# Mixtures of experts in an eight-part kernel: order of the first expert's masked parts, of the keys' projection and of the router

## The edit

In the first mixture the first expert's masked high part is formed as soon as the high part is there, ahead of the subtraction that gives the low part, and the low one after it, in two instructions in place of one; TensorE runs the first expert's eight matmuls that need only the high part, then its four on the low part. The semaphore counts nine per sequence in place of eight. The last quarter of the keys' projection moves from behind the four transposes to ahead of them. In the last mixture the router's product moves from ahead of the way down to behind its first block.

```diff
--- before.py
+++ after.py
@@ -986,11 +986,13 @@
                     dve.tensor_tensor(og[:, :, :], o_ps[:, :].rearrange("p (h k) -> p h k", k=MD),
                                       scale_o[:, :].unsqueeze(2).to_broadcast([128, MH, MD]), ALU.mult).then_inc(og_ready, 1)
                     dve.wait_ge(ogT_hi_ready, after(b + 1))
+                    dve.wait_ge(mask_loaded, after(b * 32 + 32))
+                    dve.tensor_tensor(oe[0][:, 0, :, :], mask[:, 0, :, :], ogT[:, 0].bitcast(F32), ALU.mult).then_inc(oe_ready, 1)
                     dve.tensor_tensor(ogT[:, 1], o_ps[:, :].rearrange("p (m s) -> p m s", s=S), ogT[:, 0].bitcast(F32),
                                       ALU.subtract).then_inc(ogT_lo_ready, 1)
                     dve.wait_ge(ogT_lo_ready, after(b + 1))
-                    dve.wait_ge(mask_loaded, after(b * 32 + 32))
-                    for e in range(E):
+                    dve.tensor_tensor(oe[0][:, 1, :, :], mask[:, 0, :, :], ogT[:, 1].bitcast(F32), ALU.mult).then_inc(oe_ready, 1)
+                    for e in range(1, E):
                         dve.wait_ge(out_done, after(b * 8 + (e - 1)))
                         dve.tensor_tensor(oe[e % 2][:, :, :, :].rearrange("p a m s -> p a (m s)"),
                                           mask[:, e, :, :].rearrange("p m s -> p (m s)").unsqueeze(1).to_broadcast([128, 2, 4 * S]),
@@ -1035,7 +1037,7 @@
                         act.activation(xnT[:, :, :], t_ps[:, 0:D].rearrange("p (t s) -> p t s", t=DT), ACT.Copy).then_inc(xT_ready, 1)
                     if main:
                         act.wait_ge(ogT_ps, after(b + 1))
-                        act.wait_ge(oe_ready, after(b * 8))
+                        act.wait_ge(oe_ready, after(b * 9))
                         act.activation(ogT[:, 0], o_ps[:, :].rearrange("p (m s) -> p m s", s=S), ACT.Copy).then_inc(ogT_hi_ready, 1)
                     if front:
                         act.wait_ge(s_done, after(b * 2 + 2))
@@ -1109,14 +1111,13 @@
                             last = pe.matmul(o_ps[:, h * MD:h * MD + MD], probT[:, h % 2, h // 2], v[:, h, :], start=True, stop=True)
                         last.then_inc(o_done, 1)
                     if front:
-                        project(k_ps, wk, range(1, 3))
+                        project(k_ps, wk, range(1, 4)).then_inc(k_done, 1)
                     if main:
                         pe.wait_ge(og_ready, after(b + 1))
                         for m in range(4):
                             last = pe.transpose(o_ps[:, m * S:m * S + S], og[:, 2 * m:2 * m + 2, :].rearrange("p h k -> p (h k)"), k.ident[:, :])
                         last.then_inc(ogT_ps, 1)
                     if front:
-                        project(k_ps, wk, range(3, 4)).then_inc(k_done, 1)
                         pe.wait_ge(q_ready, after(b + 1))
                         if behind:
                             pe.wait_ge(distances.square, after(b * 3 - 1))
@@ -1127,11 +1128,19 @@
                     elif main:
                         pe.wait_ge(xo_ready, after(b))
                     if main:
-                        for e in range(E):
-                            pe.wait_ge(oe_ready, after(b * 8 + (e + 1)))
+                        pe.wait_ge(oe_ready, after(b * 9 + 1))
+                        for m in range(4):
+                            for part in out_parts:
+                                pe.matmul(k_ps[:, 0:D], oe[0][:, 0, m, :], part[:, 0, m, :], start=(m == 0 and part is out_parts[0]), stop=False)
+                        pe.wait_ge(oe_ready, after(b * 9 + 2))
+                        for m in range(4):
+                            last = pe.matmul(k_ps[:, 0:D], oe[0][:, 1, m, :], out_parts[0][:, 0, m, :], start=False, stop=False)
+                        last.then_inc(out_done, 1)
+                        for e in range(1, E):
+                            pe.wait_ge(oe_ready, after(b * 9 + (e + 2)))
                             for m in range(4):
                                 last = split_product(pe, k_ps[:, 0:D], [oe[e % 2][:, a, m, :] for a in range(2)],
-                                                     [w[:, e, m, :] for w in out_parts], e == 0 and m == 0, e == E - 1 and m == 3)
+                                                     [w[:, e, m, :] for w in out_parts], False, e == E - 1 and m == 3)
                             last.then_inc(out_done, 1)
                     if front:
                         pe.wait_ge(q_ready, after(b + 2))
@@ -2858,14 +2867,20 @@
                 last.then_inc(xT_ps, 1)
             if main:
                 transpose_hidden(2)
-            if front:
+
+            def route():
                 pe.wait_ge(xT_ready, after(b + 2))
                 for t in range(DT):
                     last = pe.matmul(t_ps[:, 256:256 + E], xnT[:, t, :], w_router[:, t, :], start=(t == 0), stop=(t == DT - 1))
                 last.then_inc(logits, 1)
+
+            if front and not main:
+                route()
             if main:
                 pe.wait_ge(xo_ready, after(b))
                 for c in range(NT):
+                    if c == 4 and front:
+                        route()
                     if c % 4 == 0:
                         pe.wait_ge(hT_lo_ready, after(b * 3 + (c // 4 + 1)))
                     last = split_product(pe, o_ps[:, 0:D], (hT_hi[:, c, :], hT_lo[:, c, :]), [w[:, c, :] for w in down_parts],
```

## What the kernel has to compute

```python
x = x + jnp.tanh(g_ffn[0]) * _L0_ffn_ref(_layernorm(x, axis=-1), L0_ffn_w_q, L0_ffn_w_k, L0_ffn_w_gate, L0_ffn_value_experts, L0_ffn_output_experts)
...
x = x + jnp.tanh(g_ffn[3]) * _L3_ffn_ref(_layernorm(x, axis=-1), L3_ffn_router, L3_ffn_experts_gate, L3_ffn_experts_up, L3_ffn_experts_down, ...)

def _L3_ffn_ref(x, router, experts_gate, experts_up, experts_down, shared_gate, shared_up, shared_down):
    ...
    shared_out = jnp.einsum('bsd,dh->bsh', shared_act * shared_up_out, shared_down)
    router_probs = jax.nn.softmax(jnp.einsum('bsh,he->bse', x, router), axis=-1)
    topk_probs, topk_idx = jax.lax.top_k(router_probs, TOP_K)
    ...
    expert_out = jnp.einsum('etd,edh->eth', jax.nn.silu(gate) * up, experts_down)
    routed = jnp.einsum('eth,te->th', expert_out, coef)
    return routed.reshape(b, s, h) + shared_out
```

## Where the time went without the edit

| what | before |
|---|---|
| time, median of 3 runs | 1647.95 us (1647.32 to 1648.14) |
| profiled execution, own time | 1648.67 us |
| its span in the trace | 1646.6 us |
| mean granted TensorE clock | 0.917 of full speed |
| TensorE matmul busy | 1373.2 us, 83% |
| VectorE busy | 1139.2 us, 69% |
| ScalarE busy | 651.1 us, 40% |
| GpSimd busy | 370.4 us, 22% |

### One profiled run, no edit

One profiled execution on the slowest core, in us unless ns is written; L12 is line 12 of the kernel. 1 busy time (PEld: TensorE's weight loads), 2 busy tenths in 40 slices (PEclk: granted clock), 3 DMA queues, 4 the chain that ended last, 5 costly groups with the idle time before them and its releaser, 6 DMA issues. The chain is left out here.

```text
span 1646.6 us, 31866 instructions
## 1 busy us (share of the span) xinstructions
PE 1373.2 (83%) x9722; PEld 1161.5 (71%) x9722; DVE 1139.2 (69%) x2842; ACT 651.1 (40%) x1818; POOL 370.4 (22%) x527
## 2 busy tenths in 40 slices
PE   4659999999999999460845589998698999899998
PEld 2328888888888888350732377776587888788887
DVE  6976877788778887581758588898354656455554
ACT  3432333323233232130432277777234766433332
POOL 5850000000000000100014354444132111222221
PEclk9879999999999999675975599999799999999999
DMA  6751321113111131263664366676122232100000
GB/s 191 218 178 27 76 45 41 41 43 76 41 41 40 49 71 38 79 190 56 181 187 147 106 197 207 207 217 185 59 77 66 75 90 75 40 19 19 21 20 17
DMA packets 172902, 154.45 MB, mean 94 GB/s; under 512 B 35388, under 2 KB 162429, under 8 KB 170462
## 3 DMA queue, kind: packets, MB, share of 16 engines
q1 hardware_dynamic: 141290, 122.45, 26.6%
q10 hardware_dynamic: 31540, 31.13, 6.2%
HBM read 107.79 MB, written 45.94 MB: 93 GB/s over the span
## 5 line engine op out<-in xcount | busy, mean ns | idle before, releaser
L995 DVE TENSOR_TENSOR moa_oe<-moa_mask,moa_ogT 128x1024 fp32r<-128x1024 bf16 x128 | 155.4, 1224 | 36.7 <-PE moa_k_ps L93 33.9
L91 PE MATMUL moa_k_ps<-moa_w_out_hi,moa_oe 128*128 128x256 f32 x512 | 150.6, 294 | 13.1 <-DVE moa_oe L995 13.1
L92 PE MATMUL moa_k_ps<-moa_w_out_lo,moa_oe 128*128 128x256 f32 x512 | 144.5, 282 | 0.0
L93 PE MATMUL moa_k_ps<-moa_w_out_hi,moa_oe 128*128 128x256 f32 x512 | 144.1, 281 | 0.0
L2276 PE MATMUL L_b_ps<-L_v,L_pT 128*128 128x128 f32 x1024 | 125.5, 279 | 0.6 <-issue 0.6
L2276 PEld LDWEIGHTS L_b_ps<-L_v,L_pT 128*128 128x128 f32 x1024 | 119.2, 193 | 5.8 <-issue 5.6
L91 PEld LDWEIGHTS moa_k_ps<-moa_w_out_hi,moa_oe 128*128 128x128 f32 x512 | 97.5, 190 | 21.6 <-issue 16.2
L1911 POOL TENSOR_TENSOR L_att<-L_masked,L_mask_add 128x512 f32<-128x512 f32 x64 | 81.6, 1275 | 116.6 <-DVE L_masked L1988 116.6
L91 PE MATMUL moa_y_ps<-moa_w_value_hi,moa_xnT_hi 128*128 128x512 f32 x256 | 103.3, 403 | 0.0
L1212 PE MATMUL proj_kv_ps<-proj_cT,L_wk 128*128 128x128 f32 x256 | 37.0, 291 | 76.7 <-PEq L1303 45.2
L93 PE MATMUL moa_y_ps<-moa_w_value_hi,moa_xnT_lo 128*128 128x512 f32 x256 | 100.4, 392 | 0.0
(11 more groups left out here) (355 smaller groups left out, 3782.1 us busy)
## 6 DMA issues: line engine op xcount, KB each, us to landing
bounce<-L_rel SPq DMA_DIRECT2D x64, 258.0 KB, 3.0
moa_mask<-chosen SPq DMA_DIRECT2D x32, 512.0 KB, 6.5
L_shifted<-bounce SPq DMA_DIRECT2D x64, 256.0 KB, 4.0
L_values<-proj_v ACTq DMA_DIRECT2D x32, 136.0 KB, 3.3
L_v<-L_values SPq DMA_DIRECT2D x32, 136.0 KB, 2.9
ret_cT<-in_ctxT_pairs_dram SPq DMA_DIRECT2D x16, 256.0 KB, 2.9
ret_staged_values<-in_w_value_dram ACTq DMA_DIRECT2D x8, 512.0 KB, 4.2
ret_staged_outputs<-in_w_out_dram ACTq DMA_DIRECT2D x8, 512.0 KB, 3.9
```

The lines of the kernel that those rows point to most:

```text
L91: pe.matmul(out, x_hi, w_hi, start=first, stop=False)
L92: pe.matmul(out, x_hi, w_lo, start=False, stop=False)
L93: return pe.matmul(out, x_lo, w_hi, start=False, stop=last)
L995: dve.tensor_tensor(oe[e % 2][:, :, :, :].rearrange("p a m s -> p a (m s)"), mask[:, e, :, :].rearrange("p m s -> p (m s)").unsqueeze(1).t ...
```

## A guess before measuring

TensorE was taken to set the pace in both mixtures. 1647.95 less 8.1 (last mixture), 0 for the first mixture, plus 0.6 for delays gave 1640.5 us, range 1636.5 to 1645.0.

## Measured

Run time went down by 0.72%.

| what | after |
|---|---|
| time, median of 6 runs | 1636.45 us (1630.95 to 1640.1) |
| the kernel before, same chip, 6 runs | 1647.9 us (1647.31 to 1650.58) |
| ratio | 0.9928, 95% interval 0.9910 to 0.9946 |
| profiled execution, own time | 1638.08 us |
| its span in the trace | 1636.3 us |

A forecast was written before the change was run, and what follows sets the result against it.

The forecast's parts named there:

- the first mixture, for which the forecast put 0: First mixture: second expert starts within 0.15 us of before, gap mostly returns; 0 to 2 us less, taken as 0.
- 0.54 us of TensorE's gap: Last mixture, TensorE's wait for the transposed input's copy: 0.80 to about 0.25 us, 8.1 us less over 15 sequences.
- The later routing result: Last mixture: router's result 0.9 us later, VectorE's chain, residual sum and load of x some 0.4 us later; absorbed.
- The 0.6 us that I gave back for the delays: Term added to the forecast time for what the delays give back: 0.6 us.
- The step that failed: First mixture, second expert: starts within 0.15 us of before, so nearly all of TensorE's 0.73 us gap comes back.
- both delays: First mixture: one more instruction ahead of the second expert's product, and 0.45 us of keys' projection ahead of the transposes.
- about 0.7 us earlier: First mixture: with half the first masked product ahead, TensorE, which waited 0.73 us for it, starts about 0.7 us earlier.
- 0.43 us a sequence: First mixture, wait for the transposes' output, where the projection's move delays it: 6.9 us over 16 sequences, 0.43 each.

## Afterwards

### Why the prediction was right on one mixture and wrong on the other

The kernel got 11.45 us faster where 7.4 were forecast, 1636.45 us against 1640.5. The main cause of the gain is the router's place in the last mixture: moved alone, it made the kernel 0.53% faster by the ratio (interval 0.32 to 0.73%; 8.0 us by the medians, where the kernel before took 1643.47), and the step went from 13.60 to 13.09 us. That part was forecast. The cause of the miss is the first mixture, for which the forecast put 0 and whose stretch in the trace became 5.2 us shorter, with the steady step from 34.10 to 33.88 us. With its two edits alone the kernel took 0.14% less (interval 0.05 to 0.24%, 0.8 to 3.9 us).

- The last mixture was forecast to lose 0.54 us of TensorE's gap in each of 15 sequences, 8.1 us, because the first block of the way down needs nothing from the transposed input and fits into the wait for it. Measured: 0.51 us a step, 7.6 us in 15. That the stretch from first to last residual sum fell by 8.0 us, almost the forecast, is luck: 1.0 us of it comes from the sum at which the stretch starts, which now stands that much later behind TensorE's work (1.28 us after the next gates' first matmul, 0.30 before), while the last one doesn't. Right in mechanism and nearly in size. That TensorE would still have a gap was right too: 0.80 us became 0.34, forecast 0.25.
- The later routing result was forecast to be absorbed. It was: the coefficients come about 0.9 us later against the low parts, and VectorE's wait ahead of the next hidden values shrinks from 3.0 to 2.0 us, far from zero. The 0.6 us that I gave back for the delays never showed as a longer step.
- The step that failed is "By my sum the second expert starts within 0.15 us of where it did, so nearly all of the gap comes back there: 0 to 2 us less in all; I take 0." It started 0.39 us earlier (0.34 in the mean of twelve steps). The two traces, timeline of the same step, before:

```profile
315.22 1.90 PE L1109 MATMUL moa_o_ps<-moa_v,moa_probT 128*128 128x64 f32 x16
...
318.23 0.66 PE L1116 MATMUL moa_o_ps<-ident,moa_og 128*128 128x128 f32 x4 [0.17 <-DVE moa_og L986]
...
319.63 0.69 DVE L989 TENSOR_TENSOR moa_ogT<-moa_o_ps,moa_ogT 128x512 fp32r<-128x512 f32 x1 [1.46 <-ACT moa_ogT L1039]
...
320.54 2.36 DVE L995 TENSOR_TENSOR moa_oe<-moa_mask,moa_ogT 128x1024 fp32r<-128x1024 bf16 x2 [0.22 <-DVE moa_ogT L989]
...
323.39 0.28 PE L91 MATMUL moa_k_ps<-moa_w_out_hi,moa_oe 128*128 128x256 f32 x1
```

and after:

```profile
313.87 1.90 PE L1111 MATMUL moa_o_ps<-moa_v,moa_probT 128*128 128x64 f32 x16
...
317.00 0.60 PE L1118 MATMUL moa_o_ps<-ident,moa_og 128*128 128x128 f32 x4
...
318.44 0.69 DVE L990 TENSOR_TENSOR moa_oe<-moa_mask,moa_ogT 128x512 fp32r<-128x512 bf16 x1 [1.62 <-ACT moa_ogT L1041]
...
319.06 0.68 DVE L991 TENSOR_TENSOR moa_ogT<-moa_o_ps,moa_ogT 128x512 fp32r<-128x512 f32 x1
...
319.25 0.36 PE L1134 MATMUL moa_k_ps<-moa_w_out_hi,moa_oe 128*128 128x256 f32 x1
...
319.77 0.69 DVE L994 TENSOR_TENSOR moa_oe<-moa_mask,moa_ogT 128x512 fp32r<-128x512 bf16 x1
...
320.38 2.35 DVE L997 TENSOR_TENSOR moa_oe<-moa_mask,moa_ogT 128x1024 fp32r<-128x1024 bf16 x2
...
321.65 0.38 PE L91 MATMUL moa_k_ps<-moa_w_out_hi,moa_oe 128*128 128x256 f32 x1 [0.40 <-DVE moa_oe L997]
```

Counted from the start of the output products (315.22, 313.87), the second expert's product ends at 7.68 us before (320.54 + 2.36), at 7.73 after (320.38 + 1.22, the first of the two in that row, at the group's mean): with one instruction more in front, and the transposes later, it came only 0.05 us later. Before, 0.22 us stood between the subtraction's end (320.32) and the product that needs it; after, the low half starts 0.03 us after its subtraction (319.74), and instructions that don't depend on each other overlap (319.06 lies 0.07 ahead of the end of the 0.69 us from 318.44). The Trainium skill, page VectorE: DVE Perf Modes, section The DRAIN you can't avoid, says that the next instruction starts only when the pipeline is empty of the one in front, and that one which isn't held back starts earlier; the trace shows the earlier start, by that 0.07 us. Moving 0.45 us of projection ahead of the transposes delayed them by 0.12 us (3.01 us after the mark before, 3.13 after). The forecast took both delays as enough to bring the whole gap back. It had the first expert's matmuls start about 0.7 us earlier; they started 1.31 us earlier (6.69 us after the mark before, 5.38 after), but the weight load of the four on the low part then waited 0.3 us for it.
- What the sum left out is slack. It took the time at which the second expert's product is ready for the time at which TensorE starts on it. Before, the second product was ready at 322.90, but TensorE came to it at 323.39, 0.49 us later, since it was busy with the first expert. An earlier first expert uses that slack up before it meets a new wait. TensorE's start on the second expert lies 8.17 us after the mark before and 7.78 after; of the 0.70 us wait ahead of the first product 0.40 came back ahead of the second. That this is where it came back is shown: with the second expert's product split too, the step fell by a further 0.39 us, and with a third buffer the 0.40 us wait stayed. The step itself fell by only 0.22 us, since the stretch from the second expert's start to the residual sum grew from 11.02 to 11.12 us (means of twelve steps), almost all of it in the matmuls of experts two to eight (10.27 to 10.36). With three buffers these took 9.80 us, so they are held by the handing over of two buffers; that this is also what made them 0.1 us longer is likely and wasn't tested.
- Of the two edits in the first mixture only one helps. The split alone cut the step by 0.35 us and the kernel by 0.33%; the projection moved alone made the step 0.13 us longer and the kernel 0.20% slower (interval 0.03 to 0.37%). It fills a gap ahead of the transposes, but the step is held by a chain: transposes, ScalarE's copy, VectorE's products. What TensorE does ahead of the transposes lengthens that chain, and what it does behind them fits into its wait for the products. The forecast named the delay and its sign, and took it as part of a sum near zero. It read the gap as 0.43 us a sequence, from 6.9 us over 16 sequences. That 6.9 us counts the waits of matmuls and of weight loads together; the matmuls alone waited 1.6 us in the whole run, 0.8 of them in the last step, and 0.8 us in five of the 14 full steps. So there was even less there to fill.
- The last step of the first mixture, which prepares no next sequence and so has no projections to fill TensorE's time, was not in the sum at all. TensorE's wait there, ahead of the first masked product, before and after:

```profile
PE moa_k_ps L91 <- DVE moa_oe L995: 2.8, 1, 2.8
```

```profile
PE moa_k_ps L1134 <- DVE moa_oe L990: 1.5, 1, 1.5
```

The step fell from 35.61 to 33.35 us, 2.26, of which the wait is 1.3. Before the change the granted clock fell further and for longer behind the longer gap: 0.57 of full speed in the five microseconds from 660, mostly the lower of the two levels (1.2 GHz, half of 2.4), and 0.75 in the next five. After it the clock was 0.71 and 0.95 in the two stretches of five microseconds from 655. In the five microseconds ahead of the fall TensorE had 2.65 us of matmuls before and 3.66 us after. How much of the rest is the clock was not isolated. With both edits of the first mixture and the router as before the same step, the same code, was 34.35 us in another execution; for 1.0 us of the 2.26 the change is not shown to be the cause.
- The two mixtures together became 12.8 us shorter in the trace (5.2 and 7.6, without that shift), and 2.8 us came back between them, in code that the change doesn't touch. That part differed from execution to execution: from the first mixture's last residual sum to the last mixture's first one it was 759.7 to 767.0 us in eight traces of eight kernels, which are alike there but for the router's place at its end. So 11.45 us is known only to its interval, 8.9 to 14.8 us, and the difference between 1636.45 and the 1636.5 of the range's edge means nothing; the missing term does.

### What to carry to other kernels

When a wait is shortened by giving an engine half of its input earlier, look one item further: the gain is kept up to the slack of the second item (0.49 us here), and beyond it comes back as a wait there. Work that can stand in two places (0.45 us here) costs nothing in the wait for the other engines' chain, and lengthens the step (0.13 us here) when it is put ahead of the instruction that starts that chain. A product whose input comes late can be put behind a first block that needs no new input, if its result has slack: the router's had 4 us and used 0.9.

### What the runs showed of the hardware

VectorE's spacing varied more than the sum allowed for: 0.22 us from the subtraction's end to the product that reads its result in the kernel before, 0.03 us in the kernel after, and a start 0.07 us ahead of the end of the instruction in front where neither reads the other's result. The 0.22 us stood in 12 of the 14 full steps of the kernel before and 0.03 us in the other two; after, it was 0.03 or 0.04 us in all 14. Why they differ was not isolated. One instruction more, with the same number of elements in all, made the chain to the second product 0.05 us longer.

TensorE's clock fell at different places in the same code. The short stretch from the attention stages' last residual sum to the last mixture's first one took 14.9 us at a granted clock of 1.00 in three kernels that have it in the same form: the one before, the one with both edits of the first mixture, and the one with three buffers. It took 16.4 us at 0.90 with the split alone and with the projection moved alone, and 17.8 us at 0.81 with two experts split. With the router moved alone it took 15.7 us at 1.00. The whole change had 16.9 us at 0.90, of which 0.5 is no loss: the sum at its end now stands 1.0 us later behind TensorE's work, which itself gained 0.5; the slow part lay between 1420 and 1426 us, at a mean of 0.79 and then 0.65, a mixture of the two levels. So the slower clock cost 1.5 to 2.9 us there, and the router's place isn't its cause. The Trainium skill, page TensorE: Matmul & The Clock Gate, Part 1: The HAM clock gate, says that the gate has two levels, 1.2 and 2.4 GHz, and that the activity window behind it is free-running and isn't reset when a kernel starts. The trace agrees so far as the same work met both levels; that this makes up the whole spread of the runs is not shown.
